# A ViT tower with sixteen experts: half of the first eight experts add into a second array in memory

## The diff under test

A second array `out2` of the output's shape is laid in memory and cleared early, by nine transfers from a zeroed tile that is no longer in use. Experts 1, 3, 5 and 7 add into `out2`, and all others into the output, so up to expert 8 an expert waits for the additions of expert e - 2. After gather(14), in the turn of expert 8, GpSimd waits until the additions of experts 7 and 8 have landed and issues one accumulating transfer that adds the whole of `out2` (1152 x 192 fp32) to the output. Expert 9 and those after it wait for that transfer, and again each for the one before it.

```diff
--- before.py
+++ after.py
@@ -35,6 +35,7 @@
 SLOTS = 4
 SPLITS = 3
 YO = 4
+MERGE = 8
 XSC = 256.0
 WSC = 2048.0
 ROUNDS = 15
@@ -66,6 +67,7 @@
             return ctx.enter_context(nc.semaphore(name))
 
         xrows = nc.dram_tensor("xrows", (T, XR), fp32).ap()
+        out2 = nc.dram_tensor("out2", (T, C), fp32).ap()
 
 
         SL = NS * (SEG + 1)
@@ -288,7 +290,10 @@
         s_yt = sem("s_yt")
         s_ed = sem("s_ed")
         s_yo = sem("s_yo")
-        s_add = [sem(f"s_add{k}") for k in range(2)]
+        s_add = [[sem(f"s_add{k}{hh}") for hh in range(2)] for k in range(2)]
+        s_zero = sem("s_zero")
+        s_clear = sem("s_clear")
+        s_merge = sem("s_merge")
 
         block = ctx.enter_context(nc.Block())
 
@@ -299,6 +304,14 @@
             return units[2 * b + 2:2 * b + 4]
 
         gap = {(3 * c + 2) // 2 + 1: c for c in range(3 * FSM)}
+
+        def sum_of(e):
+
+            return 1 if e % 2 and e < MERGE else 0
+
+        def nth(e):
+
+            return len([x for x in range(e + 1) if sum_of(x) == sum_of(e)])
 
         parts = {"G": (0, 2 * F), "R": (2 * F, GR), "D": (GR, WE)}
 
@@ -348,6 +361,9 @@
                 c0, c1 = parts[x]
                 sp.dma_start(ring[:, e % SLOTS, c0:c1], wexp[x][e]).then_inc(s_we[x][e % SLOTS], 16)
 
+            sp.wait_ge(s_zero, 1)
+            for i in range(NT):
+                sp.dma_start(out2[128 * i:128 * i + 128, :], bsum[:, 0, :]).then_inc(s_clear, 16)
             sp.wait_ge(s_y, 3)
             for e in range(2):
                 for x in parts:
@@ -423,6 +439,8 @@
                     pool.wait_ge(s_pl, 4 + 2 * k + j)
                     g.tensor_tensor(r[:, i0:i1], r[:, i0:i1], half[:, i0:i1], ALU.pow).then_inc(s_rs[k], 1)
                 if k == 0:
+                    pool.wait_ge(s_tok, 1)
+                    g.memset(bsum[:, 0, :], 0.0).then_inc(s_zero, 1)
 
                     g.memset(kp[:, :, 0], NEG)
                     g.memset(bb[:, :, 0], 1.0)
@@ -440,14 +458,16 @@
                                          bass.IndirectOffsetOnAxis(idx[:, 2 * e + hh:2 * e + hh + 1], 0)).then_inc(s_xg[e], 16)
 
             def scatter(e):
-                if e:
-
-                    pool.wait_ge(s_add[0], e * 16)
-                    pool.wait_ge(s_add[1], e * 16)
+                k, n = sum_of(e), nth(e)
+                if n > 1:
+                    pool.wait_ge(s_add[k][0], 16 * (n - 1))
+                    pool.wait_ge(s_add[k][1], 16 * (n - 1))
+                if e > MERGE:
+                    pool.wait_ge(s_merge, 16)
                 for hh in range(2):
                     pool.wait_ge(s_yo, 2 * e + hh + 1)
-                    g.indirect_dma_start(out, bass.IndirectOffsetOnAxis(idx[:, 2 * e + hh:2 * e + hh + 1], 0),
-                                         yo[:, e % YO, hh, :], None, compute_op=ALU.add).then_inc(s_add[hh], 16)
+                    g.indirect_dma_start(out2 if k else out, bass.IndirectOffsetOnAxis(idx[:, 2 * e + hh:2 * e + hh + 1], 0),
+                                         yo[:, e % YO, hh, :], None, compute_op=ALU.add).then_inc(s_add[k][hh], 16)
 
             gather(0)
             g.memset(go[:], 0.0).then_inc(s_go, 1)
@@ -457,12 +477,18 @@
             for e in range(3, 6):
                 gather(e)
             pool.wait_ge(s_yd, 48)
+            pool.wait_ge(s_clear, 16 * NT)
             for e in range(E):
                 scatter(e)
                 if e + 6 < E:
                     gather(e + 6)
-            pool.wait_ge(s_add[0], 16 * E)
-            pool.wait_ge(s_add[1], 16 * E)
+                if e == MERGE:
+                    for last in (MERGE - 1, MERGE):
+                        for hh in range(2):
+                            pool.wait_ge(s_add[sum_of(last)][hh], 16 * nth(last))
+                    g.dma_start(out, out2, accum_op=ALU.add, max_dma_last_dim=6912).then_inc(s_merge, 16)
+            pool.wait_ge(s_add[0][0], 16 * nth(E - 1))
+            pool.wait_ge(s_add[0][1], 16 * nth(E - 1))
 
         @block.scalar
         def _(act):
@@ -991,8 +1017,8 @@
 
                 dve.wait_ge(s_yt, e + 1)
                 if e >= YO:
-                    dve.wait_ge(s_add[0], (e - YO + 1) * 16)
-                    dve.wait_ge(s_add[1], (e - YO + 1) * 16)
+                    for hh in range(2):
+                        dve.wait_ge(s_add[sum_of(e - YO)][hh], 16 * nth(e - YO))
                 for hh in range(2):
                     v.tensor_scalar(yo[:, e % YO, hh, :], ps[0:HC, 6, 256 * hh:256 * hh + C],
                                     xg[e][:, hh, C + e:C + e + 1], None, ALU.mult).then_inc(s_yo, 1)
```

## What the kernel has to compute

```
capacity = math.ceil(n / E * TOP_K)            # 144 for n = 1152, E = 16
topk_score, topk_ids = jax.lax.top_k(scores.T, capacity)
xg = x[topk_ids]
gate = jax.nn.silu(jnp.einsum('ecd,efd->ecf', xg, Wg))
up = jnp.einsum('ecd,efd->ecf', xg, Wu)
out = jnp.einsum('ecf,edf->ecd', gate * up, Wd)
out = out * topk_score[..., None]
y = jnp.zeros((n, d), x.dtype).at[topk_ids.reshape(-1)].add(out.reshape(-1, d))
...
h = h + (y + shared)
```

## Where the time went without the edit

| what | before |
|---|---|
| median of three executions | 296.87 us |
| the profiled execution: its time, and its span in the trace | 291.98 us, 290.0 us |
| TensorE matmul busy | 257.6 us (89%) |
| VectorE busy | 196.9 us (68%) |
| GpSimd busy | 110.2 us (38%) |
| the 32 indirect additions to the output, GpSimd | 53.5 us busy, mean 1671 ns, 30.2 us idle before |
| of the chain that ended last: transfers to the output | 19% |
| of the same chain: GpSimd issuing them | 11% |
| bytes moved | 44.11 MB, mean 152 GB/s |

### Its profile

One profiled execution on the slowest core, in us unless ns is written; L12 is line 12 of the kernel. 1 busy time (PEld: TensorE's weight loads), 2 busy tenths in 40 slices (PEclk: granted clock), 3 DMA queues, 4 the chain that ended last, 5 costly groups with the idle time before them and its releaser, 6 DMA issues.

```text
span 290.0 us, 6463 instructions
## 1 busy us (share of the span) xinstructions
PE 257.6 (89%) x2665; PEld 194.8 (67%) x2665; DVE 196.9 (68%) x487; ACT 116.9 (40%) x195; POOL 110.2 (38%) x148
## 2 busy tenths in 40 slices
PE   8999989999998869996886999999999999999800
PEld 5878974655556533334775888888888888888700
DVE  5779949879899987899847366666666666665110
ACT  2455510236860153441104655555555555532100
POOL 8000334000000300000028776777776758555550
PEclk9999999999999999999999999999999999999965
DMA  7999000000000969400112899898899886411120
GB/s 231 316 385 413 20 0 0 2 1 0 2 0 1 341 256 334 181 0 2 41 44 73 290 328 283 263 290 260 260 289 280 273 272 165 105 18 15 18 22 8
DMA packets 18726, 44.11 MB, mean 152 GB/s; under 512 B 5001, under 2 KB 9994, under 8 KB 18698
## 3 DMA queue, kind: packets, MB, share of 16 engines
q1 hardware_dynamic: 13208, 39.97, 39.7%
q0 software_dynamic: 5120, 3.70, 8.3%
q10 hardware_dynamic: 370, 0.03, 0.1%
HBM read 40.07 MB, written 3.61 MB: 151 GB/s over the span
## 4 chain that ended last, share of the span: by engine, by line
DVE 25%; DMA 24%; PE 18%; POOL 16%; issue 9%; ACT 4%; SPq 1%; POOLq 0%; DVEq 0%
DMA out_h<-R,idx 19%; POOL out_h L449 11%; PE ps L1093 6%; DVE R L909 4%; DMA R<-in_wshift 4%; POOL R L439 3%; PE ps L1144 3%; DVE bst L740 2%; PE ps L1048 2%; DVE R L925 1%; DVE R L801 1%; DMA R<-xrows,idx 1%; DVE cands L919 1%; PE ps L1337 1%; DVE h L759 1%
## 5 line engine op out<-in xcount | busy, mean ns | idle before, releaser
L449 POOL DMA_INDIRECT out_h<-R,idx x32 | 53.5, 1671 | 30.2 <-DMA out_h<-R,idx 20.4
L439 POOL DMA_INDIRECT R<-xrows,idx x32 | 39.0, 1219 | 59.1 <-DVE idx L988 49.8
L1010 DVE SCALAR_TENSOR_TENSOR xn<-ps,R 128x432 f32<-128x432 f32 x32 | 19.4, 607 | 39.3 <-ACT R L632 39.3
L1337 PE MATMUL ps<-R 128*128 128x144 f16 x576 | 44.0, 225 | 0.0
L1003 DVE SCALAR_TENSOR_TENSOR R<-ring,R 128x1536 f16<-128x1536 f32 (+1 forms) x32 | 41.9, 1353 | 3.0 <-POOL go L453 3.0
L1337 PEld LDWEIGHTS ps<-R 128*128 128x128 f16 x576 | 36.2, 97 | 2.7 <-issue 0.2
L632 ACT ACTIVATE R<-ps 128x432 f32<-128x432 f32 x32 | 17.0, 530 | 50.0 <-PE ps L1344 50.0
L601 ACT ACTIVATE R<-ring 128x1536 f16<-128x1536 f32 (+1 forms) x32 | 35.5, 1155 | 0.0
L1358 PE MATMUL ps<-xn,ring 128*128 128x144 f32 x192 | 28.1, 295 | 0.3 <-DVE xn L1010 0.3
L1093 PE MATMUL ps<-XW,R 128*128 128x193 f32 (+1 forms) x144 | 26.4, 334 | 0.0
L1144 PE MATMUL ps<-R 64*128 64x280 f32 (+7 forms) x128 | 26.0, 413 | 0.4 <-ACT R L529 0.4
(11 more groups left out here) (207 smaller groups left out, 411.1 us busy)
## 6 DMA issues: line engine op xcount, KB each, us to landing
ring<-in_wexp_gu SPq DMA_DIRECT2D x16, 768.0 KB, 4.7
ring<-in_wexp_d SPq DMA_DIRECT2D x16, 576.0 KB, 7.4
ring<-in_wexp_last SPq DMA_DIRECT2D x16, 384.0 KB, 5.8
R<-in_xwin SPq DMA_DIRECT2D x7, 576.0 KB, 13.3
R<-in_wshift SPq DMA_DIRECT2D x7, 480.0 KB, 12.5
WS<-in_wshared SPq DMA_DIRECT2D x1, 864.0 KB, 16.5
xrows<-xn SPq DMA_DIRECT2D x1, 864.0 KB
out_h<-h SPq DMA_DIRECT2D x3, 288.0 KB, 2.2
```

The costliest lines, as they stand in the source:

```text
L439: g.indirect_dma_start(xg[e][:, hh, :], None, xrows, bass.IndirectOffsetOnAxis(idx[:, 2 * e + hh:2 * e + hh + 1], 0)).then_inc(s_xg[e], 16)
L449: g.indirect_dma_start(out, bass.IndirectOffsetOnAxis(idx[:, 2 * e + hh:2 * e + hh + 1], 0), yo[:, e % YO, hh, :], None, compute_op=ALU.ad ...
L1010: v.scalar_tensor_tensor(hT[:, e % 2, 3 * q:3 * q + 3, :], ps[:, 2 + q, 0:3 * CAP].rearrange("p (m t) -> p m t", m=3), 1.0 / (XSC * WSC), ...
L1337: t.matmul(ps[:, 2 * u + q, CAP * m:CAP * m + CAP], W[:, wx, c:c + 128], x[:, xx, 0, :], start=(m == 0 and y == 0), stop=False, skip_group ...
```

## Measured

Change in run time: +1.9%.

The changed kernel took 297.71 us in the median of four executions (297.45 to 298.02). Four executions of the kernel before, among them the three above, took 294.71 us in the median (290.82 to 296.97). The ratio is 1.019, 95% interval 1.014 to 1.024. That ratio leaves out the slower executions of the kernel before, while the bare medians differ by a factor of 1.010. So against the quicker ones a loss is clear, and whether it is over 2% is not. The kernel before spreads by itself, and that matters for what the change is worth, as the last experiment shows.

The account below looks back on a forecast made before the run. TensorE was taken to bound the loop up to the last experts, with chained scatters mattering only at the end. The merge, partly caught up, makes scatter 15 4 to 8 us late: 302 us predicted, range 295.5 to 311.

Parts of the forecast that it names:

- TensorE doesn't feel the change: Expert loop: TensorE is busy without a gap up to the last experts and doesn't wait for scatters 1 to 8.
- Size of the merge: Chain before expert 9: merge issued at 236 to 238 us, takes 8 to 13 us, scatter 9 starts at 246 to 250.
- the first count: Merge's transfer: twice 55 KB an engine at the weights' rate, about 20 GB/s for each of 16, is 5.5 us.
- What the tail gives back: Scatter 9 to 15: 37 us instead of 40.1, so scatter 15 starts at 283 to 287 us, 4 to 8 late.
- The early clearing is free: Clearing of the second array: it falls into idle queues and costs nothing.
- the overlap of the first eight experts is worth nothing: Scatters 1 to 8: they overlap more, but TensorE doesn't wait for them, and the last seven experts stay chained.
- The prediction's own sum: End of the kernel: scatter 15 starts 4 to 8 us late, the loss added to the time before.
- a merge that lands within 4 us: Strongest way to no loss: scatter 9 starts at 241 us, shorter steps catch up, time stays 296.5 us; no separate chance.
- The other had it take 20 us: Slow merge: 20 us would also hold up the gather of expert 15 and cost 15 us; no separate chance.

Follow-up runs that it names:

- the last experiment: The kernel before, run again with no edit in two more executions: 301.01 us and 292.01 us.

## Looking back

### Why the prediction was right, and where it was wrong

The prediction was 302 us with a range of 295.5 to 311 us, no sizable loss and a loss over 2% about equally likely; 297.71 us lies in the range, 4.3 us under the point. "Lateness" is again the distance from the start of VectorE's first write of an expert's rows to the start of the first of its two additions. The main cause of the loss is the merge, the one transfer that adds the second array to the output, because it stands in the chain of additions just before the last seven experts. With the merge left out and everything else kept, the scatter of expert 15 started 1.8 us after its rows were begun, instead of 9.4 us, and the kernel took 291.1 us and not 297.7. Against this cost of 6.6 us stands a gain that the prediction had put at nothing: beside that kernel without the merge, the kernel before took 296.3 us in the median, 5.3 us more.

**TensorE doesn't feel the change: right.** It was busy 257.6 us before and after, and the rows of expert 15 were begun at 275.18 us, 0.36 us earlier than before.

**Size of the merge: right.** It was put at 8 to 13 us from issue to the next scatter, issued at 236 to 238 us. It was issued at 235.28 us, 0.7 us before that window, and took 11.53 us. Expert 9 started at 246.81 us, in the 246 to 250 us named; the terms themselves add up to 244 to 251 us. Behind the weight stream GpSimd's wait after the issue was 7.38 us and beside it 10.53 us, and as a plain copy the transfer took 8.61 us from issue to the next scatter and not 11.53. The prediction counted each byte twice at the weights' rate, about 20 GB/s for a busy DMA engine, or once at the scatters' 5.9. Alone the merge moved 147 GB/s with 16 engines 0.79 busy, which is 11.6 GB/s for a busy engine. Half of 20 is 10, so the first count was the nearer one. The Trainium skill, Collectives: The Full Stack, section "The bandwidth ceiling: the fold count and why AG ≠ RS ≠ AR", puts the price of an adding transfer in its two source reads, and gives half the rate of a copy for reductions between cores; here the trace shows a dearer add too, but by a third (11.53 against 8.61 us) and not by a factor of two. The Trainium skill, DMA: Bandwidth & Descriptors, section "Anatomy of one DMA — SWDGE (gpsimd) path", fits transfers issued by GpSimd with about 2.0 us and bytes at 436 GB/s, by which an estimate for 0.885 MB is 4.0 us; the trace doesn't agree, and the 7.38 us measured with the merge alone decides.

**What the tail gives back: right.** From the scatter of expert 9 to that of expert 15 the prediction took 37 us instead of 40.1; it was 37.73 us. So scatter 15 was late by 5.32 us, within the 4 to 8 us named. Steps of 5.7 to 5.9 us, clearly shorter than TensorE's 7.30 us, came in every trace only behind VectorE's last split of the weights, which ended at 262.34 us in the changed kernel. The weights had landed and the last gather was issued before that, and no run tells these apart. With the merge four experts earlier lateness was 14.0 us at expert 5 and still 15.8 us at expert 9, then 11.7 us at expert 15, and the kernel took 300.5 us. With the merge behind the weights, two steps from the end, 8.2 us remained.

**The early clearing is free: right.** In the changed kernel it was issued between 43.6 and 47.8 us; expert 0's rows were begun at 167.90 us, and at 168.26 us before.

**The step that failed: that the overlap of the first eight experts is worth nothing.** The prediction said that TensorE doesn't wait for these scatters, so the change frees the wrong part, and that only 2.9 us were to be had at the end. It then added a loss worked out from the first trace, about 5 us, to the median of before. But that trace was of one of the kernel's quicker executions, and the lateness in it can't be carried over to the median. TensorE indeed doesn't wait, yet the end of the kernel does, for a chain of additions that starts with expert 0. In the kernel before the chain that ended last runs through the additions from the first one on:

```profile
169.60 1.54 POOL out_h L449
171.15 0.30 issue
171.45 5.56 DMA out_h<-R,idx
```

With one array each expert's additions wait for those before. Up to expert 8 a step took 6.5 to 10.9 us in the three traces of the kernel before, while TensorE needs 7.30 us for an expert, so the chain can fall behind, and a large lateness is not worked off before the last experts. Another execution of the unchanged kernel took 301.0 us: it was 15.7 us late at expert 9 and 11.8 us at expert 15, with its rows begun only 0.8 us later. In two others, of 292 us, it was 3.7 us late at expert 15. With two arrays the lateness of experts 1 to 8 was 1.1 to 1.3 us in every profile taken with the merge at expert 8 or left out. This is what the change does bring. It fits that four executions of the changed kernel lie within 0.6 us, while those of the one before ran from 290.8 to 302.8 us; but without the merge four executions still spread over 2.6 us, so the chain isn't all of the spread. The changed kernel gives up 5.3 us against a quick execution of the kernel before and gains about 3 us against the slow one, and between the medians 3.0 us are left of the loss.

So the range held partly by luck. The prediction's own sum, 4 to 8 us on 296.87 us, gives 301 to 305 us. Below that it gave only one way, a merge that lands within 4 us, and that didn't happen. The time came to 297.71 us because the overlap of the first eight experts gained what the prediction had left out.

**The rivals: neither came about.** One had the merge land within 4 us, and even alone it took 7.4 us. The other had it take 20 us; the longest seen was 12.75 us from issue to the next scatter, with the merge four experts earlier.

What stays open is why one execution of the kernel before falls behind step after step from its second to its eighth expert, while another doesn't, and how late the chain is in the executions near the median, 294 to 297 us, of which none was traced.

### What to carry to other kernels

A second accumulator takes a wait out of a chain of additions only if the merge doesn't go back into the same chain: its whole latency is then paid at once, and is returned only by steps shorter than the pace of the engine that feeds them. Conversely, an engine that never waits doesn't prove a chain behind it harmless: in this kernel the overlap that TensorE never felt was worth 5.3 us between the medians. Before carrying a difference between two traces over to a median, ask whether the chain that ends the kernel is as late in other executions. Lateness against the producer, one number per expert, answers it from a single trace, and says more than busy shares do.

### What the runs showed of the hardware that was not expected

- The instruction by which GpSimd issues an indirect addition of 72 rows took 1.45 to 1.55 us, or up to 2.97 us. The long ones begin while VectorE works at the split of the weights (L1029 after the change, L1003 before), two instructions of 2.6 us together that read one fp32 array and one fp16 array from SBUF: after the change, 2.87 us at 259.93 us, with that work from 259.72 to 262.34 us. From 267 us, when no such work is left, all take 1.45 to 1.47 us. The Trainium skill, GPSIMD Engine Reference, section "Specifications", says that GpSimd shares its SBUF interfaces with VectorE and contends with instructions of two SBUF inputs; the trace agrees, but no run here takes that work away.
- The traces show this as a wait for the end of the split, not as a slower pace. In the eight traces, from 168 us on, all 22 additions that began 0.1 to 1.7 us after the start of a split ended 0.46 to 0.56 us after its end; one that began 1.8 us after the start took 2.20 us and ended later than that. The 77 that began before a split and then ran beside it took at most 1.55 us. Of 70 gathers that began during a split, 68 ended within 0.02 us of its end, such as the one after the change from 187.42 to 189.35 us, with the split from 186.72 to 189.34 us.
- The adding transfer of 0.885 MB moved 147 GB/s with the DMA engines 0.79 busy when alone, while in the kernel before, with the weights streaming from 232 to 240 us, they moved 281 GB/s at a share of 0.86.
- One kernel's executions differed by up to 12 us (290.8 to 302.8 us). In the two profiled executions furthest apart, 8.16 of 9.1 us were in the chain of additions, whose steps up to expert 7 took 8.2 to 10.9 us in the slower one.
